# A graph layer on one core: adjacency slots of 4 MB in place of 2 MB, projection weights in row order, and the last group's halves summed over 512 columns

## The edit

- A slot holds four pieces instead of two: plain loads of 4 MB, with 32 KB for each partition in one row where it was 16 KB. The ring keeps its 16 pieces, now as four slots. A slot is given back when all four of its pieces are used. One chunk of eight in a group (of four in the first part of the last group) goes to TensorE for its degrees.
- The h that the projections take as weights is copied out of the transposes' bank by ScalarE in the order of the rows (`hp_out`, and `hp_last` for the last group), where TensorE read it with a stride before.
- In the two parts of the last group one matmul takes 512 columns of a piece, both halves beside each other, and even and odd tiles add into the two 64-partition halves of `agg`; a small matmul with `pair` adds those (`join`).
- TensorE multiplies the first chunk of the first group between the projections of the prologue.
- In the tail of the loads the pieces 6 and 7 go to TensorE for their degrees instead of 7 and 8, `acc` is closed after piece 8 instead of 12, and VectorE folds pieces 8 to 15 in halves.

The diff, cut to its core:

```diff
--- before
+++ after
-    S = 2
+    S = 4
     SLOTS = RING // S
     CHUNK = S * PIECE
     NP = adj.shape[0] * RING // (NG - 1)
...
-    LEAD = 4
-    DIRECT = (8, 9)
+    LEAD = 2
+    DIRECT = 4
+    PART_DIRECT = 2
...
+        p2_banks = [h_tr[0], h_tr[1], p_mm[0], p_mm[1]]
+        def proj_last_bank(f):
+            at = f * C
+            return x_t[:, at:at + C] if at < KEPT else proj_more[:, at - KEPT:at - KEPT + C]
...
-        TAIL = ([(2 * i * PIECE, 2 * PIECE) for i in range(4)] + [(i * PIECE, PIECE) for i in range(8, RING - 1)]
-                + [((RING - 1) * PIECE, PIECE // 2), ((RING - 1) * PIECE + PIECE // 2, PIECE // 4),
-                   ((RING - 1) * PIECE + 3 * PIECE // 4, PIECE // 4)])
+        HALF, QUARTER = PIECE // 2, PIECE // 4
+        TAIL = ([(2 * i * PIECE, 2 * PIECE) for i in range(4)] + [(i * PIECE, PIECE) for i in range(8, RING - 2)]
+                + [((RING - 2) * PIECE + i * HALF, HALF) for i in range(3)]
+                + [((RING - 1) * PIECE + i * QUARTER, QUARTER) for i in range(2, 4)])
         tail_landed = [sem(f"tail_landed{i}") for i in range(len(TAIL))]
-        PART_DIRECT = (11, 12)
-        TAIL_DIRECT = (7, 8)
-        CLOSED = RING - 4
+        TAIL_DIRECT = (6, 7)
+        CLOSED = 8
         WHOLE = LAST * NP
-        FOLDED = WHOLE + RING + CLOSED + 7
+        FOLDS = 2 * (RING - CLOSED) - 2
+        FOLDED = WHOLE + RING + CLOSED + FOLDS + 1
...
+            def hp_out(c):
+                act.wait_ge(h_transposed, (c + 1) * BPC)
+                for b in range(BPC):
+                    at = c * CW + b * C
+                    nc.scalar.copy(proj[:, at:at + C].rearrange("f (s q) -> f q s", s=S),
+                                   h_tr[b][:, :].rearrange("f (q s) -> f q s", s=S)).then_inc(hp_ready, 1)
...
             root_of_var(1)
+            hp_out(0)
             h_out(0)
             p_out(0)
             x_out(3)
             square(3)
             root_of_var(2)
+            hp_out(1)
             h_out(1)
             p_out(1)
             root_of_var(3)
+            hp_out(2)
             h_out(2)
             p_out(2)
+            hp_out(3)
             h_out(3)
             p_out(3)
...
+            def hp_last(f):
+                j = f // 2
+                src = h_t[:, j * CW:(j + 1) * CW].rearrange("f (a v b s) -> f s v a b", a=S, v=2, s=S)
+                dst = proj_last_bank(f).rearrange("f (s v a b) -> f s v a b", s=2, v=2, a=S)
+                for i in range(2):
+                    nc.scalar.copy(dst[:, i], src[:, f % 2 * 2 + i]).then_inc(hp_last_ready, 1)
             act.wait_ge(out_stored, 16 * (LAST - 1))
             for f in range(CH * BPC):
+                hp_last(f)
+            for f in range(CH * BPC):
                 act.wait_ge(projected_last, f + 1)
-                at = f * C
-                dst = x_t[:, at:at + C] if at < KEPT else proj_more[:, at - KEPT:at - KEPT + C]
-                nc.scalar.copy(dst, p2_banks[f // 2 % 2][f % 2][:, :]).then_inc(proj_last_ready, 1)
-            copy_aggregate(WHOLE, LAST - 1, C)
-            copy_quarters(LAST - 1, C)
+                nc.scalar.copy(proj_last_bank(f), p2_banks[f % 4][:, :]).then_inc(proj_last_ready, 1)
...
-            open_group(LAST, WHOLE)
-            finish(LAST - 1, C, slice((LAST - 1) * C, LAST * C))
-            done, so_far = WHOLE + LEAD * S, lead
-            for m in range(LEAD, SLOTS):
-                dve.wait_ge(slot_landed[m], landed(LAST, m))
-                if m == LEAD:
-                    dve.wait_ge(acc_read, LAST + 1)
-                for j in of_slot(m):
-                    if j in PART_DIRECT:
-                        continue
-                    past = len(PART_DIRECT) if j + 1 == PART_DIRECT[0] else 0
-                    accumulate(acc, so_far, [j], done, past)
-                    done, so_far = done + 1 + past, acc
+            open_group(LAST, WHOLE, 1)
+            finish(LAST - 1, slice((LAST - 1) * C, LAST * C), agg_sb, (agg_read, LAST))
+            rest_of_group(LAST, WHOLE, first=1, end=SLOTS, direct=PART_DIRECT)
...
             def project(c):
                 for b in range(BPC):
-                    pe.wait_ge(h_t_ready, c * BPC + b + 1)
+                    pe.wait_ge(hp_ready, c * BPC + b + 1)
                     if c >= 1:
                         pe.wait_ge(proj_ready, (c - 1) * BPC + b + 1)
+                    elif b == 0:
+                        pe.wait_ge(w_landed, 64)
                     for i in range(MPB):
-                        m, s = divmod((c * BPC + b) * MPB + i, S)
-                        last = nc.tensor.matmul(p_mm[b][:, i * P:(i + 1) * P], by_chunk[:, m, :, s], w2[:, :],
+                        at = c * CW + b * C + i * P
+                        last = nc.tensor.matmul(p_mm[b][:, i * P:(i + 1) * P], proj[:, at:at + P], w2[:, :],
                                                 start=True, stop=True)
                     last.then_inc(projected, 1)
-            def project_last():
-                for f in range(CH * BPC):
-                    if f >= 4:
-                        pe.wait_ge(proj_last_ready, f - 3)
-                    for i in range(MPB):
-                        j, u = divmod(f * MPB + i, TL // 2)
-                        m, s = divmod(j, S)
-                        for a in range(S):
-                            last = nc.tensor.matmul(
-                                p2_banks[f // 2 % 2][f % 2][a * P // S:(a + 1) * P // S, i * P:(i + 1) * P],
-                                by_last[:, m, a, u, :, s], w2[:, :], start=True, stop=True)
-                    last.then_inc(projected_last, 1)
+            def project_last(f):
+                pe.wait_ge(hp_last_ready, 2 * (f + 1))
+                if f >= 4:
+                    pe.wait_ge(proj_last_ready, f - 3)
+                for i in range(MPB):
+                    last = nc.tensor.matmul(p2_banks[f % 4][:, i * P:(i + 1) * P],
+                                            proj_last_bank(f)[:, i * P:(i + 1) * P], w2[:, :], start=True, stop=True)
+                last.then_inc(projected_last, 1)
+            def proj_last(tile):
+                f, at = divmod(tile * D, C)
+                return proj_last_bank(f)[:, at:at + D]
...
+            def aggregate_part(at, width):
+                tiles = width * TL // PIECE
+                for t in range(tiles):
+                    tile = at * TL // PIECE + t
+                    last = nc.tensor.matmul(agg[tile % 2 * D:(tile % 2 + 1) * D, :], proj_last(tile),
+                                            ring[:, at + t * C:at + (t + 1) * C],
+                                            start=(tile < 2), stop=(tile >= NT - 2))
+                return last
...
+            def degrees_part(src, first=False, final=False):
+                tiles = src.shape[1] // C
+                for t in range(tiles):
+                    i = t % 4
+                    last = nc.tensor.matmul(quarters[i * Q:(i + 1) * Q, :], ones[:, 0:Q], src[:, t * C:(t + 1) * C],
+                                            start=(first and t < 4), stop=(final and t >= tiles - 4))
+                return last
...
+            def add_quarters_part(n):
+                pe.wait_ge(quarters_read, n + 1)
+                for half in range(2):
+                    last = nc.tensor.matmul(deg[half * D:(half + 1) * D, 0:PC], pick[:, P:P + D],
+                                            quarters_sb[:, half * PC:(half + 1) * PC], start=True, stop=True)
+                return last
+            def degrees_on(src):
+                for t in range(src.shape[1] // C):
+                    for half in range(2):
+                        at = t * C + half * PC
+                        last = nc.tensor.matmul(deg[half * D:(half + 1) * D, 0:PC], ones[:, :], src[:, at:at + PC],
+                                                start=False, stop=True, skip_group_check=True)
+                return last
+            def join(n):
+                pe.wait_ge(agg_read, n + 1)
+                for half in range(2):
+                    last = nc.tensor.matmul(joined[half * D:(half + 1) * D, 0:PC], pair[:, :],
+                                            agg_sb[:, half * PC:(half + 1) * PC], start=True, stop=True)
+                last.then_inc(joined_ready, 1)
...
                 project(c)
-            pe.wait_ge(x_t_ready, CH * BPC)
+                if c == 1:
+                    pe.wait_ge(x_t_ready, CH * BPC)
+                    pe.wait_ge(slot_landed[0], landed(0, 0))
+                    aggregate(0, 0)
+                if c == 2:
+                    aggregate(0, 1)
+            for i in range(2, S):
+                last = aggregate(0, i)
+            last.then_inc(pieces_used, S)
...
             with pe.Fori(0, LAST - 1) as g:
-                for k in range(2, NCH):
+                for k in range(1, NCH):
                     whole_chunk(g, k)
                 pe.wait_ge(agg_read, g + 1)
-                whole_chunk(g + 1, 0)
```

(128 more changed lines are left out.)

157 lines of the change are left out of this document (81 added, 76 removed).

## What the kernel has to compute

```
h   = relu(layernorm(x))
deg = sum(adj, axis=1)
nb  = (adj @ h) / max(deg, 1)
out = x + relu(concat([h, nb], axis=1) @ W.T)
```

## The kernel as it stood

| | |
|---|---|
| time, median of 3 (lowest to highest) | 654.14 us (654.10 to 654.18) |
| profiled execution: its own time, and its span | 654.14 us, 652.3 us |
| busy: TensorE, VectorE, ScalarE | 545.4, 564.2, 34.5 us |
| bytes moved by DMA, mean rate over the span | 272.92 MB, 418 GB/s |
| packets of the queue that loads | 19,872 |
| loads of 2 MB: number, issue to landing | 124, 33.4 us |
| chain that ended last, by engine | DMA 69%, PE 26%, DVE 3% |

### One profiled run, no edit

One profiled execution on the slowest core, in us unless ns is written; L12 is line 12 of the kernel. 1 busy time (PEld: TensorE's weight loads), 2 busy tenths in 40 slices (PEclk: granted clock), 3 DMA queues, 4 the chain that ended last, 5 costly groups with the idle time before them and its releaser, 6 DMA issues.

```text
span 652.3 us, 7345 instructions
## 1 busy us (share of the span) xinstructions
PE 545.4 (84%) x2984; PEld 199.8 (31%) x2984; DVE 564.2 (86%) x307; ACT 34.5 (5%) x60; POOL 1.8 (0%) x14
## 2 busy tenths in 40 slices
PE   3799999797886978879698797878879789988896
PEld 3643332222221222222222222222222226444553
DVE  6899998969899698996989969898898969889797
ACT  5510000000000000000000000000000002000000
POOL 1000000000000000000000000000000000000000
PEclk9899999999999999999999999999999999999999
DMA  8999999999999999999999999999999999999993
GB/s 349 429 426 425 427 431 423 432 431 423 432 431 423 432 431 423 431 432 423 431 431 424 431 431 424 430 426 431 429 431 424 427 431 425 428 428 426 427 417 129
DMA packets 21503, 272.92 MB, mean 418 GB/s; under 512 B 2672, under 2 KB 2928, under 8 KB 4720
## 3 DMA queue, kind: packets, MB, share of 16 engines
q1 hardware_dynamic: 19872, 270.54, 97.7%
q10 hardware_dynamic: 1616, 2.16, 0.9%
HBM read 270.60 MB, written 2.10 MB: 418 GB/s over the span
## 4 chain that ended last, share of the span: by engine, by line
DMA 69%; PE 26%; DVE 3%; ACT 1%; issue 1%; SPq 0%; DVEq 0%
DMA ring<-adj 58%; PE agg L516 20%; DMA ring<-adj_parts 10%; PE x_tr L526 3%; PE p_mm L478 1%; DVE lead L357 1%; DMA proj<-x 1%; DVE proj L315 1%; PE p_mm L490 1%; PE h_tr L490 1%; DVE var L322 1%; DVE proj L333 0%; DVE neg_mean L312 0%; PE x_tr L464 0%; DVE tmp_sb L384 0%
## 5 line engine op out<-in xcount | busy, mean ns | idle before, releaser
L516 PE MATMUL agg<-ring,proj 128*64 128x512 f32 x1792 | 403.9, 597 | 69.8 <-DMA ring<-adj 68.3
L357 DVE TENSOR_TENSOR acc<-acc,ring 128x2048 f32<-128x2048 f32 x143 | 327.8, 2292 | 46.0 <-DMA ring<-adj 39.5
L516 PEld LDWEIGHTS agg<-ring,proj 128*64 128x64 f32 x1792 | 122.7, 137 | 348.0 <-issue 219.4
L357 DVE TENSOR_TENSOR lead<-lead,ring 128x2048 f32<-128x2048 f32 x50 | 114.6, 2292 | 25.1 <-DMA ring<-adj 18.3
L516 PE MATMUL agg<-ring,x_t 128*64 128x256 f32 x320 | 36.7, 382 | 3.9 <-DMA ring<-adj_parts 3.1
L526 PE MATMUL x_tr<-ring,ones 128*32 128x512 f32 (+1 forms) x288 | 31.2, 551 | 9.0 <-DMA ring<-adj 7.7
L263 ACT COPY agg_sb<-agg 128x512 f32<-128x512 f32 (+1 forms) x9 | 4.8, 539 | 475.4 <-PE agg L516 475.4
L516 PEld LDWEIGHTS agg<-ring,x_t 128*64 128x64 f32 x320 | 23.0, 137 | 18.6 <-DMA ring<-adj_parts 4.0
L384 DVE RECIPROCAL tmp_sb<-tmp_sb 128x512 f32<-128x512 f32 (+1 forms) x9 | 27.0, 2998 | 0.3
L516 PE MATMUL agg<-ring,proj_more 128*64 128x256 f32 x192 | 22.7, 383 | 3.6 <-DMA ring<-adj_parts 3.6
L357 DVE TENSOR_TENSOR lead<-ring 128x2048 f32<-128x2048 f32 x9 | 20.6, 2290 | 1.8 <-DMA ring<-adj 1.3
(11 more groups left out here) (61 smaller groups left out, 119.9 us busy)
## 6 DMA issues: line engine op xcount, KB each, us to landing
ring<-adj SPq DMA_DIRECT2D x112, 2048.0 KB, 33.4
ring<-adj_parts SPq DMA_DIRECT2D x12, 2048.0 KB, 33.4
ring<-adj_parts SPq DMA_DIRECT2D x7, 1024.0 KB, 32.4
proj<-x SPq DMA_DIRECT2D x4, 512.0 KB, 5.7
out<-x_t ACTq DMA_DIRECT2D x7, 256.0 KB, 9.6
ring<-adj_parts SPq DMA_DIRECT2D x1, 512.0 KB, 31.1
ring<-adj_parts SPq DMA_DIRECT2D x2, 256.0 KB, 27.5
out<-x_t ACTq DMA_DIRECT2D x2, 128.0 KB, 4.3
```

Of the source, the lines that this page charges most:

```text
L357: nc.vector.tensor_tensor(to[:, :], so_far[:, :], piece(j), ALU.add).then_inc(pieces_added, grown)
L516: last = nc.tensor.matmul(agg[half * D:(half + 1) * D, 0:width], weights(first + t), at[:, t, half, :], start=(first + t == 0), stop=(firs ...
```

## A guess before measuring

The prediction took the transfers to bound the kernel: 654.1 us less 6.2 for faster flow and 0.4 at the end, with no gap expected, about 647.5 us, range 644 to 653.5.

## Timing with the edit

Change in run time: -0.34%.

The changed kernel takes 652.13 us (median of 8, 650.45 to 653.90), the kernel before, timed beside it, 654.18 us (median of 8, 653.97 to 655.97). The ratio is 0.9966 (95% interval 0.9952 to 0.9981): faster by 0.34%, about 2 us, where 6.6 us were forecast.

The account below looks back on a forecast made before the run.

Parts of the forecast that it names:

- The flow: Plain loads through the whole kernel: 4 MB loads with 32 KB rows run at 433 GB/s, saving 6.2 us.
- a cost of 0.10 us for each load: Plain loads: each load costs about 0.10 us beside its bytes, and a 4 MB load saves one such cost.
- 62 loads saved: Plain loads: the 124 loads of 2 MB become 62, which gives about 6 us.
- I expect no gap: Start and steady state: coarser slots come free in time, so the loads never stop; no time lost.
- the first slot free near 39 to 40 us: Start: VectorE's sums free slot 0 then, while the first 18.9 MB of loads last until about 46 us.
- the strongest way against it: Per-load saving not real for longer rows, queue dry some 3 us: about 657 us; slower given 0.12.
- The end: Behind the last byte: fewer late sums on TensorE, more adds on VectorE; 0 to 1 us gained, 0.4 in the sum.
- The forecast's count of VectorE's folds: End of the kernel: VectorE has about 0.7 us more to add than before.

## Review

### Why the prediction was right in its direction and wrong in its size

**Main cause.** The transfers bound this kernel, and rows of 32 KB let them flow at 432 GB/s instead of 428. That is the only gain that the runs show: with each 4 MB slot loaded as two loads of 2 MB with 16 KB rows, and everything else of the change left, the kernel took 656.3 us, 4.2 us more than the changed kernel's 652.1 and 2.1 us more than the kernel before. The rest of the change gave half of that back.

**The flow, forecast at 6.2 us, is worth 4.2.** The largest step that failed is the size of this term. From 1 MB loads at 420 GB/s and 2 MB loads at 428 the forecast took a cost of 0.10 us for each load that a longer one saves, and left open whether it sits in the load or in the row. It also counted 62 loads saved, where the trace has 60: the four 2 MB loads of the tail stay as they were. The 420 came from the tail, not from a clean measure: with nothing but loads, 1 MB loads flowed at 422 and 2 MB loads at 428 to 429, and the same working gives 0.07 to 0.08 us. With nothing but loads, 224 MB took 562.4 us in 2 MB loads with 16 KB rows, 561.9 in 4 MB loads with 16 KB rows, and 557.7 in 4 MB loads with 32 KB rows. So the cost is one of the row, about 9.4 ns on each DMA engine; merging two loads saves (562.40 - 557.69) / 56 = 0.084 us there, and 4.2 / 60 = 0.07 us in the kernel, not 0.10. Part of the gap between 0.084 and 0.07 seems to lie at the start, where the shorter rows left less of a dip (372 GB/s from 40 to 50 us, the changed kernel 354). That the rows get longer, and not only the loads, is a condition that the forecast did not name: with 4 MB loads of 16 KB rows only 0.5 us would have been gained there. It held here by the way in which the slots were laid out.

**"I expect no gap" at the start was wrong; it cost about 1.2 us.** The forecast had the first slot free near 39 to 40 us. It looked at VectorE, which is done with that slot at about 41.2 us, and took TensorE to be no later. But TensorE must multiply four pieces instead of two before that slot is free, behind projections that wait for the copies in row order (1.0 us for each 512 columns, where a copy in place takes 0.59). The first reload went out at 47.5 us instead of 39.9, after the loads issued at the start had run out, and from 40 to 50 us the loads flowed at 354 GB/s. With the first slot's pieces multiplied earlier in the prologue it goes out at 43.1 us, the dip is gone, and the kernel takes 651.0 us. The forecast had named a queue that runs dry for some 3 us, there or at a group's end, as the strongest way against it; at the start it came, at less than half of that. The copies themselves were not the mistake: without them the weights have a stride of four elements, and the kernel takes 654.7 us.

**The end, forecast at 0.4 us gained, gave nothing; of the 2.1 us that the rest of the change costs, about 0.9 is left for it.** The rows agree. In a near-median execution of the changed kernel (652.04 us) the last bytes land some 3 us earlier than in the kernel before (the loads' traffic ends at 639.5 us instead of 643.0), but the program ends only 2.1 us earlier, so about one microsecond is lost behind the bytes. Whole slots of 4 MB arrive later than their first half did, and TensorE needs 7.0 us for one where it needed 3.7. In the changed kernel it works with hardly a stop through the last group and comes to the first part's last slot at 599.7 us, just when that has landed; from there 43 us of work are left for it, and VectorE's folds end about 1 us behind it. The engines are then behind the last bytes and not held by them. Single remedies did nothing or little: less work for TensorE in the last two groups (three quarters of the degree sums that it makes there straight from the pieces left out) 652.1 us, that one slot loaded as two halves that land apart 652.3, the last eight slots loaded so, by which TensorE starts on that slot 1.9 us earlier, 651.35, 8 us less work for VectorE in the tail 651.05. The forecast's count of VectorE's folds (0.7 us more than before) was about right, their start was not: it let them follow the bytes, and they follow the first part's finish (616.8 us in that execution, the first fold at 624.9).

**The sum.** 654.2 - 4.2 (rows) + 1.2 (start) + 0.9 (end) = 652.1. The 0.9 is what remains, and the run with eight slots in halves gives back 0.8; both, and the 1.2, are near the spread of the runs, so the split between start and end is good to half a microsecond at best. Of the 4.5 us by which the forecast was too low, 2.0 lie in the flow, 1.2 at the start and 1.3 at the end. The 512 columns of the parts are worth nothing that shows (652.4 us with the parts over 256 columns again; the changed kernel itself gave 652.1 and, run again, 652.4).

**Left open.** The changed kernel's runs spread over 3 us, those of the kernel before mostly over less than 1. In its slowest profile TensorE's clock was down in one slot near the end (below). TensorE is 1.9 us later there than in the near-median profile at the first part's last slot (601.6 against 599.7 us), and so are VectorE's last fold and the time (653.90 against 652.04 us). That fits, but no run held the clock still to show it.

### What to carry to other kernels

Where transfers bind, look at the length of a row in the partition as well as at the size of the load: here, with nothing but loads, 32 KB rows gave 0.8% over 16 KB rows, and bigger loads with the same rows gave 0.1%. But a slot is free only when the last of its pieces is used by the slowest engine, so before slots are doubled, follow the first and the last slot through every engine that reads them; both ends of this kernel gave back half the gain. Three small edits there together (the first slot multiplied earlier, the last eight slots loaded in halves, the first part's degrees summed sooner) took the kernel to 649.4 us, a further 2.7 us, more than the change itself gave. When two engines and the loads are late by the same amount, taking work from one shows little: test them together.

### What the runs showed of the hardware

A row costs about 9.4 ns of a DMA engine's time beside its bytes, between 16 and 32 KB, and a load as such 0.48 / 56 = 9 ns: with 16 engines busy from a full queue, hardly anything hangs on the number of loads. What it is in a row that costs this time, no run here separates. Loads over 64 partitions, alternating between the halves, flowed at 210 GB/s, half of the 428 over 128.

Weights of 128x128 float32 load in 192 ns in a row, 196 with a stride of two elements, and 329 with a stride of four (medians of 64); 16 matmuls with them take 2.08 us in a row and 4.00 with a stride of four, at full clock.

TensorE's clock was granted in full from 60 us to the last fold in the kernel before, which late in the run works 3.7 us and waits 1.2 to 1.8 us at a time. In the changed kernel, with work in bursts of 7 us and waits of 2 to 3 us between, it falls now and then (0.93 on average from 400 to 500 us, 0.97 in the near-median profile). It is not the same in each run: in the slowest profile (653.9 us) the degrees of the last whole group's fifth slot ran after a wait of 3.2 us, most of the time at 1.2 GHz, and took 6.48 us,

```profile
531.12 6.48 PE L555 MATMUL x_tr<-ring,ones 128*32 128x512 f32 x32 [3.23 <-DMA ring<-adj]
```

```profile
531.00:534.00 3.00, 2.88 (x16) 0.79 (x20) 2.90 (x2) 2.70 (x5) 0.00 (x0) 0.50 0.99 426
```

and in another profile of the same kernel (652.04 us), after the same wait, 3.64 at 2.4 GHz:

```profile
530.97 3.64 PE L555 MATMUL x_tr<-ring,ones 128*32 128x512 f32 x32 [3.26 <-DMA ring<-adj]
```
